# Routing of a mixture of experts: running counts by one scan, constants and last stores moved out of the block, first scale ahead of the second gather

## The chip, the cores and the metric

The kernel runs on one core of a Trainium2 chip. The metric is the device time of one execution in microseconds, as the median of several runs. The core has TensorE (PE, matrix products), VectorE (DVE), ScalarE (ACT), GpSimd (POOL) and SyncE (SP), which in this kernel issues the plain DMAs. The engines run their own instruction streams and meet at semaphores.

## The reference

The whole is a decoder of two layers over `x` (32 x 256 tokens of 256 features) with a context of 32 x 77 x 128. Layer 0: linear attention, a cross-attention of 16 heads, a small mixture of experts. Layer 1: a gated retention, a cross-attention of one head, a mixture of experts. The change touches the last one, cut to its core:

```python
tokens = layer_norm(inputs.reshape(-1, H)) * ln_gamma + ln_beta        # 8192 tokens, H = 256
logits = tokens @ gate_weight.T                                        # E = 8 experts
probs = softmax(logits, axis=-1)
top1 = jnp.argmax(logits, axis=-1)
onehot = jax.nn.one_hot(top1, E, dtype=jnp.int32)
rank_e = jnp.cumsum(onehot, axis=0) - onehot
rank = jnp.sum(rank_e * onehot, axis=-1)
keep = rank < CAPACITY                                                 # 512
weight = jnp.take_along_axis(probs, top1[:, None], axis=-1)[:, 0]
# kept tokens: gelu(token @ wi[e]) @ wo[e], weighted; all tokens: residual, then a norm without parameters
```

## The kernel before

Tokens lie 128 to a tile (partition = token in the tile), 64 tiles. `program` (L2429 on) runs stages one after the other; each is a `Block`, in which every engine has its own list of instructions, and the next block starts when all engines have finished theirs.

Stage A (`linear_attention`, L19) opens the kernel: SP loads the inputs, POOL copies each batch for TensorE (L75), DVE copies the products out (L189).

Stage E (`cross_attention_and_tokens`, L1625) is the second cross-attention. It leaves the router's `logits` and `tok_scale` in SBUF. ScalarE writes, for each batch, `fin` (what a token gives that no expert takes) and `res` (the token as the experts need it). SP stores them by groups of four batches, `res` to the DRAM tensor `x5_d` (L1712) and `fin` to `out` (L1713), and waits for all stores at the end of the block (L1715).

Stage G (`route`, L2023) makes the table of which token goes to which slot of which expert. POOL writes number rows by iota (L2083 to L2086) and clears the gather buffer `xg` (L2087). DVE turns the numbers to floats (L2141 to L2145), scales the logits and finds the one-hot (L2146 to L2154), the probability and its three bfloat16 parts (L2156 to L2165). TensorE multiplies the one-hot by a triangle, `ps_in` (how many tokens of the same tile stand before, L2101), and by ones, `ps_tot` (totals of each tile, L2102). DVE makes running sums over the 64 tiles by doubling, six pairs of a copy and an addition (L2171, L2172), subtracts the totals (L2174), adds, picks and reduces to a rank for each token (L2175 to L2177). The counts are tile-major, [tile, expert]. Then for each tile DVE compares the rank with 0..511 (L2182, eight buffers in turn) and TensorE multiplies the match by `content`, five products that POOL makes once the one-hot and the parts are there (L2091), into `ps_place` (L2107). DVE reads off the table (L2190 to L2197). SP meanwhile loads the weights of experts 0 and 1 (L2019, L2020).

Stage H (`moe_ffn`, L2200) runs the eight experts with two buffers. POOL issues the gathers of 4 x 128 tokens from `x5_d` (L2269), after a copy of the slots (L2264) and a wait for it, and the scatters to `out` (L2283); it also makes the scale of each norm (`norm_scale`, L2254, L2257). DVE makes the statistics (L2378, L2383), applies them (L2387) and adds the expert's output (L2398). TensorE transposes (L2312) and does the two layers (L2319, L2331). POOL's order at the start, written by hand:

```python
gather(0, 0, 0)
gather(1, 1, 1)
norm_scale(0, EPS)
```

Of the kernel before, what the change touches and what calls it, by code (L numbers as in the profile page):

```python
# [11 lines left out]
P = 128  # L12
# [6 lines left out]
def linear_attention(nc, res, ident, x_in, wthT, wphT, wgT, prefetch):  # L19
# [7 lines left out]
    with ExitStack() as ctx:  # L27
# [27 lines left out]

        block = ctx.enter_context(nc.Block())
# [14 lines left out]
        def _(pool):  # L71
# [4 lines left out]

            pool.wait_ge(x_loaded, 16)
# [108 lines left out]
        def _(dve):  # L186
# [7 lines left out]

            copy_tp(0, 0)
# [1429 lines left out]
def cross_attention_and_tokens(nc, res, ident, ones, ctxT, w, w_loaded, logits, tok_scale, gate_bias, gammaT, betaT, gateT, x5_d, out):  # L1625
# [6 lines left out]
    with ExitStack() as ctx:  # L1632
# [39 lines left out]
        fin = sb("fin", [P, B, NT, D])  # L1672
# [34 lines left out]
        @block.sync  # L1707
        def _(sp):
            for g in range(B // GROUP):
                group = slice(g * GROUP, (g + 1) * GROUP)  # L1710
                sp.wait_ge(x5_ready, (g + 1) * GROUP)
                sp.dma_start(x5_d.rearrange("(b t p) d -> p b t d", p=P, t=NT)[:, group], res[:, group]).then_inc(x5_out, 16)  # L1712
                sp.dma_start(out.rearrange("b (t p) d -> p b t d", p=P)[:, group], fin[:, group]).then_inc(fin_out, 16)  # L1713
            for s in (x5_out, fin_out):
                sp.wait_ge(s, B // GROUP * 16)  # L1715
# [147 lines left out]
        def _(act):  # L1863
# [24 lines left out]
            def x5_apply(b):  # L1888
                act.wait_ge(minus_ready, b + 1)
                for t in range(NT):  # L1890
                    nc.scalar.activation(fin[:, b, t], res[:, b, t], ACT.Identity, scale=scale_n[:, 1, t:t + 1], bias=minus[:, 1, t:t + 1])
# [131 lines left out]
def route(nc, ones, logits, tok_scale, gate_bias, before, table, capacity, xg, prefetch):  # L2023
# [12 lines left out]
    with ExitStack() as ctx:  # L2036
# [6 lines left out]
        no_i = sb("no_i", [P, E], I32)  # L2043
        no = sb("no", [P, E])
        no8 = sb("no8", [P, E])
# [4 lines left out]
        onehot = sb("onehot", [P, NTILE, E])  # L2050
# [4 lines left out]
        run = [sb(f"run{i}", [P, NTILE, E]) for i in range(2)]  # L2055
        tot = sb("tot", [P, NTILE, E])
        offset = sb("offset", [P, NTILE, E])
        ahead = sb("ahead", [P, NTILE, E])
        rank = sb("rank", [P, NTILE])
        rank_i = sb("rank_i", [P, capacity], I32)  # L2060
        rank_no = sb("rank_no", [P, capacity], mybir.dt.float16)
        tile_i = sb("tile_i", [P, NTILE], I32)
        place_i = sb("place_i", [P, NTILE], I32)
        part = sb("part", [P, PARTS, NTILE])
# [9 lines left out]
        ps_in = ctx.enter_context(nc.psum_tensor("G_ps_in", [P, NTILE, E], F32))  # L2074
# [478 lines left out]
```

## Time and profile before

| | us |
|---|---|
| median of 3 runs (lowest, highest) | 2552.14 (2550.23, 2553.39) |
| the profiled execution: time | 2550.59 |
| its span, first to last instruction | 2548.7 |
| mean granted clock of TensorE | 0.962 of full |
| busy: PE / PE weight load | 2292.9 / 1551.3 |
| busy: DVE / ACT / POOL | 1550.5 / 1144.7 / 879.6 |

The page cuts the span into 40 slices of 63.7 us; a digit is the busy share in tenths, and the line of the clock is what the throttle granted of full speed. Stage G with the stores before it falls mostly into the slice with the 3:

```profile
PE   8998999999999998889999999999999699639996
PEclk9999999999999999989999999999999799859998
```

In the answers below, "idle before" in square brackets is the time in which the engine stood before the instruction, and what ended it. A line with "xN" merges N instructions that follow each other.

### The profile page before, as it was taken

The numbers are of one execution on the slowest core, as the hardware profiler recorded it, in microseconds if no ns is written. First come the engines' busy times: TensorE is split into PE (matmuls) and PEld (weight loads), VectorE is DVE, ScalarE is ACT, GpSimd is POOL, SyncE is SP. The second block draws the span as 40 slices with busy tenths as digits, with TensorE's granted clock in tenths as the row PEclk, the third lists the DMA queues.
The fourth block names the chain that finished last, engine by engine and source line by source line (L and its number), as shares of the span: only waits on it lengthen the run. The fifth ranks groups of instructions, "written<-read, shape, count | busy, mean of one in ns | idle before, by whom it ended". The sixth has DMA issues, their size and how long they took to land. (4 is left out here: it accounts for less than half of the span.)

```text
span 2548.7 us, 55118 instructions
## 1 busy us (share of the span) xinstructions
PE 2292.9 (90%) x20584; PEld 1551.3 (61%) x20584; DVE 1550.5 (61%) x3362; ACT 1144.7 (45%) x2461; POOL 879.6 (35%) x1263
## 2 busy tenths in 40 slices
PE   8998999999999998889999999999999699639996
PEld 6765666666666665546566666665666477526664
DVE  1227777777778776556666666666666477562222
ACT  3333333333433332226666666666666277602221
POOL 1111111010101110004666656656665367532342
PEclk9999999999999999989999999999999799859998
DMA  5100000000000000220000000000000022222330
GB/s 155 55 1 2 1 0 0 0 0 0 0 0 0 0 0 1 71 82 1 0 0 0 0 0 0 0 0 0 0 0 1 1 66 99 99 80 66 113 105 27
DMA packets 53286, 65.32 MB, mean 26 GB/s; under 512 B 6257, under 2 KB 46150, under 8 KB 53240
## 3 DMA queue, kind: packets, MB, share of 16 engines
q1 hardware_dynamic: 50168, 56.60, 6.9%
q0 software_dynamic: 3072, 8.07, 1.0%
q8 instruction: 32, 0.52, 0.1%
q14 instruction: 14, 0.11, 0.0%
HBM read 44.01 MB, written 20.97 MB: 25 GB/s over the span
## 5 line engine op out<-in xcount | busy, mean ns | idle before, releaser
L369 PE MATMUL B_ps_s<-B_xk,B_xT 128*32 128x308 f32 x4096 | 285.1, 424 | 12.8 <-ACT B_xk L504 12.8
L390 PE MATMUL B_ps_m<-B_wo,B_oT 128*128 128x256 f32 x1024 | 239.5, 387 | 2.1 <-ACT B_oT L523 2.1
L1513 DVE TENSOR_TENSOR D_att<-D_ps_s,D_dexp 128x1024 f32<-128x1024 f32 x128 | 154.5, 1207 | 130.3 <-ACT D_dexp L1331 124.0
L1083 POOL TENSOR_SCALAR_AFFINE_SELECT D_att<-D_att 128x1024 f32<-128x1024 f32 x128 | 140.1, 1094 | 258.0 <-DVE D_att L1513 258.0
L491 ACT ACTIVATE B_prob<-B_prob 128x616 f32<-128x616 f32 x128 | 92.9, 726 | 300.5 <-DVE B_prob L602 300.5
L390 PEld LDWEIGHTS B_ps_m<-B_wo,B_oT 128*128 128x128 f32 x1024 | 190.5, 191 | 52.4 <-ACT B_oT L523 18.2
L369 PEld LDWEIGHTS B_ps_s<-B_xk,B_xT 128*32 128x32 f32 x4096 | 125.2, 109 | 147.8 <-issue 26.1
L600 DVE TENSOR_REDUCE B_mx<-B_ps_s 128x8 f32<-128x616 f32 x128 | 101.1, 790 | 151.3 <-PE B_ps_s L369 151.3
L285 POOL TENSOR_TENSOR B_veps<-B_mv,eps 128x2 f32<-128x2 f32 x32 | 6.2, 194 | 537.3 <-DVE B_mv L584 537.3
L1091 POOL TENSOR_TENSOR D_orms<-D_oms,D_half 128x32 f32<-128x32 f32 x32 | 174.0, 5439 | 2.7
L1182 PE MATMUL D_ps_s<-D_q2T,D_kT 32*128 32x256 f32 x1024 | 145.8, 400 | 6.7 <-DVE D_att L1513 3.6
L1331 ACT ACTIVATE D_dexp<-D_ps_e 128x1024 f32<-128x1024 f32 x128 | 132.6, 1036 | 9.8 <-PE D_ps_e L1174 9.4
L618 DVE STREAM_TRANSPOSE B_pT<-B_prob 128x384 f32<-128x384 f32 x256 | 132.8, 557 | 4.4
L1369 ACT ACTIVATE D_q2T<-D_ps_f,D_head_mask 128x256 f32<-128x256 f32 x128 | 53.7, 470 | 175.4 <-PE D_ps_f L1158 175.4
L1135 PE MATMUL D_ps_f<-D_wqk,D_xT 128*128 128x512 f32 x256 | 128.1, 624 | 0.8 <-ACT D_xT L1335 0.8
L1135 PE MATMUL D_ps_f<-D_wvg,D_xT 128*128 128x512 f32 x256 | 125.1, 612 | 0.0
L504 ACT ACTIVATE B_xk<-B_ps_m 128x462 f32<-128x462 f32 (+1 forms) x192 | 86.5, 516 | 75.7 <-PE B_ps_m L346 75.7
L612 DVE TENSOR_TENSOR B_prob<-B_prob,B_rinv 128x616 f32<-128x616 f32 x128 | 117.2, 916 | 4.4
L608 DVE TENSOR_REDUCE B_rsum<-B_prob 128x8 f32<-128x616 f32 x128 | 100.5, 785 | 28.5 <-ACT B_prob L491 28.5
L1182 PEld LDWEIGHTS D_ps_s<-D_q2T,D_kT 32*128 32x128 f32 x1024 | 89.9, 184 | 44.7 <-issue 23.7
L2319 PE MATMUL H_ps_h<-H_tokT,wi 128*128 128x512 f32 x256 | 113.3, 601 | 1.6 <-ACT H_tokT L2359 1.6
L2331 PE MATMUL H_ps_d<-wo,H_hT 128*128 128x256 f32 x512 | 113.0, 379 | 0.0
(313 smaller groups left out, 5040.9 us busy)
## 6 DMA issues: line engine op xcount, KB each, us to landing
res<-in_x SPq DMA_DIRECT2D x16, 512.0 KB, 3.5
x_d<-res SPq DMA_DIRECT2D x8, 1024.0 KB, 4.5
out<-E_fin SPq DMA_DIRECT2D x8, 1024.0 KB, 7.1
wi<-in_L_ffn_wi SPq DMA_DIRECT2D x8, 1024.0 KB, 5.2
wo<-in_L_ffn_wo SPq DMA_DIRECT2D x8, 1024.0 KB, 7.6
C_wgu<-in_L_ffn_gate_up SPq DMA_DIRECT2D x8, 512.0 KB, 3.6
C_wdn<-in_L_ffn_down_proj SPq DMA_DIRECT2D x8, 256.0 KB, 2.8
B_wqT<-in_L_xattn_WqT SPq DMA_DIRECT2D x1, 1024.0 KB, 11.5
```

The lines of the kernel that those rows point to most:

```text
L369: last = nc.tensor.matmul(ps_s[u % 2][q * G:(q + 1) * G, g, 0:HQ * S], xT[:, par, k, (2 * u + g) * G:(2 * u + g + 1) * G], xk[:, par, k].r ...
L390: last = nc.tensor.matmul(ps_m[:, bank, 0:D], oT[:, m, t * P:(t + 1) * P], wo[:, m], start=m == 0, stop=m == MT - 1)
L612: nc.vector.tensor_tensor(p, p, rinv[:, u].unsqueeze(2).to_broadcast([P, 2 * HQ, S]), ALU.mult).then_inc(prob_ready, 1)
L618: last = nc.vector.transpose(pT[:, :, :, tok].rearrange("p a h j -> p h a j"), prob[:, u % 2, g].rearrange("p h (a j) -> p h a j", j=G))
L1083: nc.gpsimd.affine_select(out=att[:, n % 2], in_=att[:, n % 2], compare_op=ALU.is_ge, fill=0.0, base=0, pattern=[[0, HT], [1, P]], channel ...
L1091: nc.gpsimd.tensor_tensor(orms[:], oms[:], half32[:], ALU.pow).then_inc(orms_ready, 1)
L1135: last = nc.tensor.matmul(ps_f[bank][:], xT[:, k, t * P:(t + 1) * P], w[:, k], start=k == 0, stop=k == KD - 1)
L1182: last = nc.tensor.matmul(ps_s[:, bank, hf * T:(hf + 1) * T], kT[rows, c, hf], q2T[rows, c, hf].rearrange("p e i -> p (e i)"), start=True, ...
L1331: nc.scalar.activation(dexp[:, n % 2], ps_e[:].rearrange("p a n -> p (a n)"), ACT.Exp).then_inc(exp_ready, 1)
L1513: nc.vector.tensor_tensor(att[:, n % 2].rearrange("p h i -> p (h i)"), ps_s[:].rearrange("p a n -> p (a n)"), dexp[:, n % 2], ALU.mult).th ...
L2319: last = nc.tensor.matmul(ps_h[m % 2][:], wi[:, u, k, m * P:(m + 1) * P], tokT[:, k], start=k == 0, stop=k == KD - 1)
L2331: last = nc.tensor.matmul(ps_d[t // 2][:, t % 2], hT[:, m, t * P:(t + 1) * P], wo[:, u, m], start=m == 0, stop=m == MI - 1)
```

## The change

`RouterNumbers` holds the number rows and the mask of the scan; it is filled in stage A. The totals are laid out expert-major, and one scan with a mask that is zero at each expert's first tile gives the running sums with the tile's own total in them; the triangle from the host has 1 subtracted everywhere, so `ps_in` takes that total off again. The stores of the last four batches have buffers and semaphores of their own, which POOL waits for in stage H. In stage H the slots of experts 0 and 1 are read from the table, and the scale of expert 0 stands ahead of gather 1.

```diff
@@ linear_attention: POOL, then DVE
+            router.numbers(nc).then_inc(numbers, 1)
             pool.wait_ge(x_loaded, 16)
...
+            dve.wait_ge(numbers, 1)
+            router.convert(nc)
             copy_tp(0, 0)
@@ cross_attention_and_tokens
-        fin = sb("fin", [P, B, NT, D])
+        fin = sb("fin", [P, B - GROUP, NT, D])
...
+                late = g == B // GROUP - 1
+                sp.dma_start(x5_d.rearrange("(b t p) d -> p b t d", p=P, t=NT)[:, group], res[:, group])\
+                    .then_inc(x5_late if late else x5_out, 16)
+                sp.dma_start(out.rearrange("b (t p) d -> p b t d", p=P)[:, group], fin_late[:] if late else fin[:, group])\
+                    .then_inc(out_late if late else fin_out, 16)
             for s in (x5_out, fin_out):
-                sp.wait_ge(s, B // GROUP * 16)
+                sp.wait_ge(s, (B // GROUP - 1) * 16)
@@ new class RouterNumbers
+    def numbers(self, nc):
+        nc.gpsimd.iota(self.no_i[:], [[1, self.n_expert]], base=0, channel_multiplier=0)
+        nc.gpsimd.iota(self.rank_i[:], [[1, self.capacity]], base=0, channel_multiplier=0)
+        nc.gpsimd.iota(self.where_i[:, 0], [[1, self.n_tile]], base=0, channel_multiplier=0)
+        return nc.gpsimd.iota(self.where_i[:, 1], [[0, self.n_tile]], base=1, channel_multiplier=1)
+
+    def convert(self, nc):
+        nc.vector.tensor_copy(self.rank_no[:], self.rank_i[:])
+        nc.vector.tensor_copy(self.where[:], self.where_i[:])
+        nc.vector.tensor_copy(self.no[:], self.no_i[:])
+        nc.vector.tensor_scalar(self.no8[:], self.no_i[:], float(self.n_expert), None, ALU.add)
+        nc.vector.memset(self.go_on[:, :, 0:1], 0.0)
+        nc.vector.memset(self.go_on[:, :, 1:self.n_tile], 1.0)
@@ route: POOL
-            nc.gpsimd.iota(no_i[:], [[1, E]], base=0, channel_multiplier=0).then_inc(consts, 1)
-            nc.gpsimd.iota(rank_i[:], [[1, capacity]], base=0, channel_multiplier=0).then_inc(consts, 1)
-            nc.gpsimd.iota(tile_i[:], [[1, NTILE]], base=0, channel_multiplier=0).then_inc(consts, 1)
-            nc.gpsimd.iota(place_i[:], [[0, NTILE]], base=1, channel_multiplier=1).then_inc(consts, 1)
             nc.gpsimd.memset(xg[:], 0.0)
             pool.wait_ge(onehot_ready, 1)
-            pool.wait_ge(parts_ready, 1)
             for k in range(PARTS):
-                nc.gpsimd.tensor_tensor(content[:, :, k * E:(k + 1) * E], onehot[:],
-                                        part[:, k].unsqueeze(2).to_broadcast([P, NTILE, E]), ALU.mult).then_inc(content_ready, 1)
+                if k == 2:
+                    pool.wait_ge(parts_ready, 1)
+                of = where[:, k] if k < 2 else part[:, k - 2]
+                nc.gpsimd.tensor_tensor(content[:, :, k * E:(k + 1) * E], by_tile(onehot),
+                                        of.unsqueeze(2).to_broadcast([P, NTILE, E]), ALU.mult).then_inc(content_ready, 1)
@@ route: TensorE (by_tile swaps the two free axes, flat joins them)
-            nc.tensor.matmul(ps_in[:], before[:], onehot[:], start=True, stop=True)
-            nc.tensor.matmul(ps_tot[:], ones[:], onehot[:], start=True, stop=True).then_inc(counted, 1)
+            nc.tensor.matmul(flat(ps_tot), ones[:], flat(onehot), start=True, stop=True).then_inc(totals, 1)
+            nc.tensor.matmul(flat(ps_in), before[:], flat(onehot), start=True, stop=True).then_inc(counted, 1)
@@ route: DVE
-            dve.wait_ge(consts, 4)
-            nc.vector.tensor_copy(rank_no[:], rank_i[:])
-            nc.vector.tensor_copy(part[:, 0], tile_i[:])
-            nc.vector.tensor_copy(part[:, 1], place_i[:])
-            then(nc.vector.tensor_copy(no[:], no_i[:]))
-            nc.vector.tensor_scalar(no8[:], no[:], float(E), None, ALU.add)
...
-            nc.vector.tensor_tensor(onehot[:], per_expert(no), per_tile(first), ALU.is_equal).then_inc(onehot_ready, 1)
+            nc.vector.tensor_tensor(by_tile(onehot), per_expert(no), per_tile(first), ALU.is_equal).then_inc(onehot_ready, 1)
...
+            dve.wait_ge(totals, 1)
+            then(nc.vector.tensor_tensor_scan(flat(run), flat(router.go_on), flat(ps_tot), 0.0, ALU.mult, ALU.add))
             dve.wait_ge(counted, 1)
-            then(nc.vector.tensor_copy(tot[:], ps_tot[:]))
-            then(nc.vector.tensor_copy(run[0][:], tot[:]))
-            k, i = 1, 0
-            while k < NTILE:
-                nc.vector.tensor_copy(run[1 - i][:, 0:k], run[i][:, 0:k])
-                then(nc.vector.tensor_tensor(run[1 - i][:, k:], run[i][:, k:], run[i][:, 0:NTILE - k], ALU.add))
-                k, i = 2 * k, 1 - i
-            then(nc.vector.tensor_tensor(offset[:], run[i][:], tot[:], ALU.subtract))
-            then(nc.vector.tensor_tensor(ahead[:], ps_in[:], offset[:], ALU.add))
+            then(nc.vector.tensor_tensor(ahead[:], ps_in[:], run[:], ALU.add))
             then(nc.vector.tensor_tensor(ahead[:], ahead[:], onehot[:], ALU.mult))
-            then(nc.vector.tensor_reduce(rank[:], ahead[:], AX.X, ALU.add))
+            then(nc.vector.tensor_reduce(rank[:], by_tile(ahead), AX.X, ALU.add))
@@ moe_ffn: gather
-                pool.wait_ge(staged, e + 1)
-                pool.sem_inc(seen)
+                if n is None:
+                    pool.wait_ge(staged, e + 1)
+                    pool.sem_inc(seen)
                 for i in range(TI):
+                    of = slots[:, u, i, 0:1] if n is None else table[:, n * TI + i, 0:1]
...
+            pool.wait_ge(x5_late, 16)
             gather(0, 0, 0)
+            norm_scale(0, EPS)
             gather(1, 1, 1)
-            norm_scale(0, EPS)
+            pool.wait_ge(out_late, 16)
@@ kernel
-    arrays["before"] = (row < col).astype(np.float32)
+    arrays["before"] = (row < col).astype(np.float32) - 1
```

## Rows read from the trace of the kernel before

**Rows 1.** The page: busy time (share of span) x instructions, by engine

```profile
PE 2292.9 (90%) x20584; PEld 1551.3 (61%) x20584; DVE 1550.5 (61%) x3362; ACT 1144.7 (45%) x2461; POOL 879.6 (35%) x1263
```

**Rows 2.** Times by stretch: last stores, placement, first expert

```profile
core 0: us, PE busy (x) PEld busy (x) DVE busy (x) ACT busy (x) POOL busy (x), PEclk, DMA share, GB/s
2223.00:2231.00 8.00, 0.00 (x0) 0.00 (x0) 0.00 (x0) 0.00 (x0) 0.05 (x1) 0.50 0.79 262
2255.00:2272.00 17.00, 15.24 (x256) 12.42 (x256) 16.64 (x64) 0.00 (x0) 0.00 (x0) 0.50 0.00 1
2290.00:2309.00 19.00, 17.37 (x40) 8.10 (x39) 3.17 (x12) 6.91 (x10) 1.61 (x3) 0.81 0.00 1
```

**Rows 3.** Waits of TensorE in the expert loop: us in total, times, longest

```profile
PE H_ps_x L2312 <- DVE H_ng L2387: 6.1, 6, 1.3
```

**Rows 4.** SyncE: its wait, and its issues in time (start, duration, queue, line)

```profile
SPq L1715 <- DMA out<-E_fin: 6.5, 1, 6.5
...
2223.36 0.59 SPq L1713 DMA_DIRECT2D out<-E_fin  x1
2230.94 0.37 SPq L2019 DMA_DIRECT2D wi<-in_L_ffn_wi  x1
```

**Rows 5.** In order of time: end of stage E, constants, first logits

```profile
2221.86 1.08 ACT L1893 ACTIVATE res<-res,E_minus,E_scale_n 128x256 f32<-128x256 f32 x2
...
2231.90 1.99 DVE L2141 CAST G_rank_no<-G_rank_i 128x512 f16<-128x512 int32 x1 [11.08 <-POOL G_place_i L2086]
...
2234.28 0.68 DVE L2146 TENSOR_TENSOR logits<-logits,tok_scale 128x512 f32<-128x512 f32 x1
```

**Rows 6.** In order of time: one-hot, counts, weights, content, match

```profile
2239.22 0.69 DVE L2154 TENSOR_TENSOR G_onehot<-G_no,G_first 128x512 f32<-128x512 f32 x1
...
2239.97 2.08 PE L2101 MATMUL G_ps_in<-G_onehot,before 128*128 128x512 f32 x2 [25.55 <-DVE G_onehot L2154]
...
2241.84 1.92 PE L2102 MATMUL G_ps_tot<-G_onehot,ones 128*128 128x512 f32 x2
...
2242.29 0.22 DVE L2165 TENSOR_TENSOR G_part<-G_rest,G_head 128x64 f32<-128x64 f32 x1
2242.66 6.40 POOL L2091 TENSOR_TENSOR G_content<-G_onehot,G_part 128x512 bf16<-128x512 f32 x5 [9.05 <-DVE G_part L2165]
...
2254.75 16.89 DVE L2182 TENSOR_SCALAR G_match<-G_rank_no,G_rank 128x512 bf16<-128x512 f16 x64
```

**Rows 7.** In order of time: gathers, statistics and scale of expert 0

```profile
2274.89 1.29 POOL L2269 DMA_INDIRECT xg<-x_d,H_slots  x1 [0.99 <-POOL H_slots L2264]
...
2283.50 0.38 DVE L2383 BATCH_NORM_AGGREGATE H_mv<-H_st 128x2 f32<-128x6 f32 x4
...
2285.09 1.00 POOL L2269 DMA_INDIRECT xg<-x_d,H_slots  x1 [0.30 <-issue]
2286.16 0.25 POOL L2254 TENSOR_SCALAR H_veps<-H_mv 128x4 f32<-128x4 f32 x1
```

**Rows 8.** The page: DMA issues by line, KB each, us to landing

```profile
wo<-in_L_ffn_wo SPq DMA_DIRECT2D x8, 1024.0 KB, 7.6
```

**Rows 9.** In order of time: first work of POOL and VectorE in stage A

```profile
7.08 1.17 POOL L75 COPY A_xn<-res 128x512 f32<-128x512 f32 x2 [5.64 <-DMA res<-in_x]
...
11.72 0.42 DVE L189 COPY A_tp<-A_ps_tp 128x256 f32<-128x256 f32 x1 [11.72 <-PE A_ps_tp L100]
```

**Rows 10.** Groups by line and form: busy us, mean ns | idle before

```profile
L2171 DVE COPY G_run<-G_run 128x32 f32<-128x32 f32 x1 | 0.9, 933 | 0.0
L2171 DVE COPY G_run<-G_run 128x64 f32<-128x64 f32 x1 | 0.2, 195 | 0.0
L1540 DVE RECIPROCAL D_eg<-D_eg 128x512 f32<-128x512 f32 x32 | 107.3, 3353 | 1.1
L299 POOL COPY B_ctx_k<-ctxT 128x154 f32 x15 | 12.7, 845 | 0.8 <-PE B_ps_m L337 0.8
L299 POOL COPY B_ctx_k<-ctxT 128x154 f32<-128x154 f32 x1 | 0.3, 312 | 0.2 <-POOL B_prob L313 0.2
```

More of the change, by code:

```diff
@@ L2020, in load_experts, with __init__, sb, route @@
     sp.dma_start(wo[:, u], wo_d[e].rearrange("(k p) n -> p k n", p=P)).then_inc(w_in[u], 16)
-def route(nc, ones, logits, tok_scale, gate_bias, before, table, capacity, xg, prefetch):
+class RouterNumbers:
+    def __init__(self, nc, ctx, n_tile, n_expert, capacity):
+        def sb(name, shape, dt=F32):
+            return ctx.enter_context(nc.sbuf_tensor("R_" + name, shape, dt))
+        self.no_i = sb("no_i", [P, n_expert], I32)
+        self.rank_i = sb("rank_i", [P, capacity], I32)
+        self.where_i = sb("where_i", [P, 2, n_tile], I32)
+        self.no = sb("no", [P, n_expert])
+        self.no8 = sb("no8", [P, n_expert])
+        self.rank_no = sb("rank_no", [P, capacity], mybir.dt.float16)
+        self.where = sb("where", [P, 2, n_tile])
+        self.go_on = sb("go_on", [P, n_expert, n_tile])
+        self.run = sb("run", [P, n_expert, n_tile])
+        self.n_tile, self.n_expert, self.capacity = n_tile, n_expert, capacity
+    def numbers(self, nc):
[10 more added lines that the diff above has]
+        nc.vector.memset(self.go_on[:, :, 1:self.n_tile], 1.0)
+def route(nc, ones, logits, tok_scale, gate_bias, before, table, capacity, xg, router, prefetch):
     NTILE, E = logits.shape[1], logits.shape[2]
@@ L2041, in sem @@
             return ctx.enter_context(nc.semaphore("G_" + name))
[L2043 to L2045 removed]
+        no, no8, rank_no, where, run = router.no, router.no8, router.rank_no, router.where, router.run
         top = sb("top", [P, NTILE])
@@ L2054, in route @@
         prob = sb("prob", [P, NTILE])
[L2055 to L2058, printed above, removed]
+        ahead = sb("ahead", [P, E, NTILE])
         rank = sb("rank", [P, NTILE])
[L2060 to L2064, printed above, removed]
+        part = sb("part", [P, PARTS - 2, NTILE])
         weight = sb("weight", [P, NTILE])
@@ L2197, in _, with moe_ffn @@
             nc.vector.tensor_tensor(slots[:, :, :, 1].bitcast(F32), weight2[:], w2, ALU.add)
-def moe_ffn(nc, ident, half, gammaT, betaT, table, x5_d, xg, wi, wo, w_in, wi_d, wo_d, out, capacity):
+def moe_ffn(nc, ident, half, gammaT, betaT, table, x5_d, xg, wi, wo, w_in, wi_d, wo_d, out, x5_late, out_late, capacity):
     E, _, I = wi_d.shape
@@ L2488, in program @@
             clear_used_semaphores(nc)
-            cross_attention_and_tokens(nc, res, ident, ones, ctxT, w5, w5_loaded, logits, tok_scale, gate_bias, gammaT, betaT, gateT, x5_d, out)
+            cross_attention_and_tokens(nc, res, ident, ones, ctxT, w5, w5_loaded, logits, tok_scale, gate_bias, gammaT, betaT, gateT, x5_d,
+                                       fin_late, x5_late, out_late, out)
         wi_d, wo_d = i["L1_ffn_wi"], i["L1_ffn_wo"]
@@ L2500, in prefetch_experts @@
                 load_experts(sp, wi, wo, w_in, wi_d, wo_d, e, e)
-        route(nc, ones, logits, tok_scale, gate_bias, before, table, CAPACITY, xg, prefetch_experts)
-        moe_ffn(nc, ident, half, gammaT, betaT, table, x5_d, xg, wi, wo, w_in, wi_d, wo_d, out, CAPACITY)
+        route(nc, ones, logits, tok_scale, gate_bias, before, table, CAPACITY, xg, router, prefetch_experts)
+        moe_ffn(nc, ident, half, gammaT, betaT, table, x5_d, xg, wi, wo, w_in, wi_d, wo_d, out, x5_late, out_late, CAPACITY)
 CAPACITY = 512
```

39 lines of the change are left out of this document (23 added, 16 removed).

## The prediction

> **What bounds the kernel now.** I read the page first, then the times and granted clock by stretch, then the queue waits of SyncE, then the order of time from the last stores to the first expert. TensorE is busy for 90% of the span [rows 1], so only a stretch in which it stands can give much. There is one: between the end of the second cross-attention (stage E) and the first expert it has no work at all from 2223 to 2231, and in the routing it works on small placement products at half of its clock [rows 2]. All of that stretch is one chain in series, and it moves the end of the kernel one to one, because everything behind it hangs on the first expert. In the expert loop behind it TensorE waits only 6.1 us in six pieces [rows 3]; the change leaves that loop's order alone, so I take it as moved and not as changed.
>
> The chain has these links. SyncE has issued the last two stores at 2223.36 + 0.59 = 2223.95 and then waits 6.5 us for the last of them [rows 4]; ScalarE, the last of the compute engines, was done at 2222.94 [rows 5]. The next block starts 0.49 us after that wait, at 2230.94 [rows 4]. VectorE converts constants until 2234.28, computes logits to one-hot until 2239.91, weights until 2242.51, waits for the counts, makes running sums and ranks, and starts the 64 match instructions at 2254.75 [rows 5, 6]. They take 16.89 us [rows 6], the table is made, and the first gather starts at 2274.89 [rows 7]. Its data are normalised, but POOL takes up the scale only at 2286.16, after the gathers of expert 1 [rows 7].
>
> **The change part by part**, in times of the trace of before.
>
> The wait for the last stores. It moves to POOL: the rows for the gathers ahead of gather 0, those of the output ahead of the expert loop. The first gather comes tens of microseconds after the issue and the store takes 7.1 us (2223.36 to about 2230.45, from the wait that ends it) [rows 4], so both waits are passed at once; behind them on POOL are the gathers and the loop, which nobody reaches earlier. Nothing else is late at 2223.95 [rows 5]. With the same 0.49 us between blocks the routing starts at 2224.44 instead of 2230.94: 6.5 us gone. SyncE now sends the four weight loads while the stores are in flight, behind them in its queue. A 1 MB load of this kind lands in 7.6 us [rows 8]; even four of them one after the other, 30 us, behind the store's end at 2230.5, are there by 2261, and the first expert's products begin after 2270 by the sum below. Cost nothing.
>
> The constants. Four iotas go from 2230.94 to 2231.90, when VectorE's cast is released by the last of them, and the conversions run until 2234.28 [rows 4, 5]. VectorE then starts on the logits at once, so 3.3 us go. The same 1.0 us on POOL and 2.4 us on VectorE (twice that with the two new memsets) come to the first stage, where POOL has no input before 7.08 and VectorE none before 11.72 [rows 9]. Nothing is late there: cost nothing, and without that cover at most 5 us.
>
> So the one-hot is ready 5.63 us (2234.28 to 2239.91) behind 2224.5, at 2230.13.
>
> Weights. In before they take another 2.60 us, to 2242.51 [rows 6]. The change lets POOL start two of its five content products as soon as the one-hot is there, and these now lie beside VectorE's small copies and casts. What that costs the rows show: a copy of 32 elements beside POOL's content took 0.93 us, as did two smaller ones ahead of it, and one of 64 elements after it 0.195 us [rows 10]. That is 0.73 us for each copy that meets a POOL product. Two meet one (the first product ends about 2231.5, the second about 2232.8; after that POOL waits for the weights): 2230.13 + 2.60 + 2 x 0.73 = 2234.19. The end without any collision is 2232.73.
>
> Counts. TensorE's two pairs of products go from 2239.97 to 2243.76 [rows 6], so 3.79 us from the one-hot: 2234.0, now before VectorE asks. The totals alone, now first, are there 2 us earlier. They cost nothing.
>
> Running sums. Between the totals and the match VectorE had a wait and 18 instructions; now it has the scan, an addition, a product and a reduction. No row shows a scan. The bounds for 512 elements are a plain two-input instruction, 0.69 us, and the slowest element rate of VectorE, the reciprocal with 3.35 us [rows 6, 10]; it is nearest in kind to the first (one multiply and add an element, like the other routing steps), so I take 0.69. With gaps of 0.03: 2234.19 + 0.05 + 0.69 = 2234.93, and three more at 0.72 give 2237.10. One of these or the first match meets a content product: 0.73 more, 2237.83. The Trainium skill says (DVE: opcode table, instruction layouts, handler registers and perf-mode slots, section Datapath and trigger behaviour) that the built-in scan feeds back backwards in the pipe and runs at half throughput. As an estimate from that page a scan of 512 elements would take some 1.2 us, and the sum would end 0.5 us later.
>
> The match starts at 2237.83 instead of 2254.75: 16.92 us gone, the 9.8 of wait and constants in it. POOL's content ends at 2234.19 + 0.15 + 3 x 1.28 = 2238.2, or 2238.9 with a collision (five took 6.40 us, 1.28 each [rows 6]). TensorE needs it before it places, but VectorE has eight match buffers, so at 16.89 / 64 = 0.264 us each it stops only after 2.1 us, at 2239.9. Hidden by 1.0 us.
>
> The gathers. The copy's own wait goes from ahead of gather 0. The first gather began 0.99 us behind the copy [rows 7], most of it the issue itself; between nothing and 0.5 us, I take 0.25. The scale of expert 0 now stands ahead of gather 1. Its statistics are ready at 2283.50 + 0.38 = 2283.88 [rows 7]; with 0.19 to POOL it starts at 2284.07 instead of 2286.16: 2.09 us. Gather 1 comes later by the 1.7 us of the scale and is needed only when TensorE has done more than half of expert 0; at 2309, some 20 us after its first product, it had done the first layer and no more [rows 2]. But its first issue (1.0 us each, [rows 7]) may now lie beside the four normalising instructions of VectorE, and no row shows the two together: between 0 and 1.0 us, I take 0.3.
>
> **Sum:** 16.92 + 0.25 + 2.09 - 0.3 = 18.96 us. The profiled execution took 2550.59 us around its span of 2548.7; 2550.59 - 18.96 = 2531.6. The median of the three runs is 1.55 us above that execution, so against the median it is 2533.2. I forecast 2533.
>
> **Rivals.**
> *POOL's content gets slower and holds the match* (15%). It now reads the one-hot with a step of 64 elements, and more beside VectorE. For it: a POOL copy of 154 elements took 0.31 us alone and 0.85 us on average beside VectorE [rows 10], so 0.53 more an instruction is possible. Against it: the five of before ran beside VectorE too, at 1.28 us. With 1.81 us each the first two end at 2233.9, the weights at 2235.0, the last three at 2240.6, and the match, which cannot start beside them, is there 2.8 us later: 2536. The Trainium skill (GPSIMD Engine Reference, section Performance pitfalls for Q7 kernels) states that reading SBUF with a step of more than 8 bytes costs half as much again an element. Applied here it would give 1.9 us for each product and nearly the same time; no run here shows that it holds for built-in instructions.
>
> *The start of the routing is bound by something else* (9%): the 6.5 us hid what the engines need before the new block. The trace can't show it, because nothing ran there. For it: the new block now starts while the DMA engines are full, as they were (share 0.79) in the idle stretch [rows 2]. Against it: the 0.49 us between wait and block. It gives back up to 6.5 us: 2539.7.
>
> *The change does nothing measurable* (3%): the waits are passed on and the loop's period absorbs the shift. Then 2552. Against it: the loop starts with the first expert and has no fixed end.
>
> *Slower: the clock* (3%). At 2223 to 2231 and at 2255 to 2272, the placement, TensorE is granted 0.50, its lower level of 1.2 GHz, and in 2290 to 2309 on average 0.81 [rows 2]; with 1.0 after the rise, (1 - 0.81) x 19 / 0.5 = 7.2 us of that stretch are still at the lower level. A routing that is 13 us shorter might change when the higher level comes back in the experts. Each microsecond at the lower level costs half a microsecond; the gain is lost when it lasts 38 us longer, and with 60 us it would be 2533 + 30 = 2563. Placement in before did not raise the clock, so there is little for it to lose.
>
> **How the numbers follow.** The forecast has 70%. Its own range is 2529.5 (own time of the profile, no collision: 2531.6 - 3 x 0.73 = 2529.4) to 2537 (median, with the first rival's 2.8 and the scale's gain partly lost). To leave out no more than 2 in 10, it reaches to the second rival: 2529.5 to 2540. A difference of about 0.2%, 5 us, is what a measurement of this kernel can tell from none. Faster by more: 70 + 15 + 9 = 94%; within it 3%; slower 3%.
>
> **What would show it.** In the profile after: SyncE's wait of 6.5 us gone, and the first logits instruction about 0.5 us behind the last store's issue; one-hot to match 7.7 us instead of 14.8; a scan of 0.7 us (1.2 by the page); one or two casts of 0.9 us among the weights; content products of 1.28 us; POOL's scale some 0.2 us behind VectorE's statistics and gather 1 behind it; the expert loop with its old period. The prediction is wrong if the first logits instruction is late with nothing before it, if match instructions stop behind content, or if the first expert's products take clearly more than before.

## The result

The changed kernel takes 2534.8 us (median of 4 runs, 2532.91 to 2534.86), the kernel before in the same runs 2552.76 us: ratio 0.9928, 95% interval 0.9911 to 0.9945. Timed again with the experiments it took 2535.57 against 2554.64 us, ratio 0.9926 (0.9910 to 0.9942). The forecast was 2533. The profiled execution took 2534.86 us around its span. The page of it:

```profile
span 2532.9 us, 55103 instructions
PE 2296.7 (91%) x20584; PEld 1552.4 (61%) x20584; DVE 1544.5 (61%) x3349; ACT 1145.2 (45%) x2461; POOL 880.3 (35%) x1263
```

No engine's busy time tells of the gain: against [rows 1] VectorE worked 6 us less and TensorE 4 more. It lies between the last stores and the first expert, in waits and in a chain that one engine at a time works on. In order of time, the end of stage E and the start of the routing after (start us, duration us, engine or queue, line):

```profile
2224.86 0.36 SPq L1717 DMA_DIRECT2D x_d<-res  x1
2225.26 0.58 SPq L1719 DMA_DIRECT2D out<-fin_late  x1
...
2226.38 0.69 DVE L2176 TENSOR_TENSOR logits<-logits,tok_scale 128x512 f32<-128x512 f32 x1 [3.66 <-PEq L1636]
```

The last store is issued at 2225.26 + 0.58 = 2225.84, and 0.54 us later the first logits instruction runs. In before it was 10.33 us, from 2223.95 to 2234.28 [rows 4, 5]. The same stretch as [rows 6], from the one-hot to the match:

```profile
2231.33 1.02 DVE L2184 TENSOR_TENSOR G_onehot<-R_no,G_first 128x512 f32<-128x512 f32 x1
...
2232.40 2.08 PE L2137 MATMUL G_ps_tot<-G_onehot,ones 128*128 128x512 f32 x2 [16.08 <-DVE G_onehot L2184]
2232.43 2.63 POOL L2127 TENSOR_TENSOR G_content<-G_onehot,R_where 128x512 bf16<-128x512 f32 x2 [4.28 <-DVE G_onehot L2184]
...
2233.48 0.33 DVE L2189 TENSOR_SCALAR G_weight<-G_prob 128x64 f32<-128x64 f32 x1
2233.85 1.26 DVE L2190 CAST G_head<-G_weight 128x64 bf16<-128x64 f32 x1
...
2235.85 0.22 DVE L2195 TENSOR_TENSOR G_part<-G_rest,G_head 128x64 f32<-128x64 f32 x1
2235.98 1.21 DVE L2197 TENSOR_TENSOR_SCAN R_run<-R_go_on,G_ps_tot 128x512 f32<-128x512 f32 x1
2236.14 4.40 POOL L2127 TENSOR_TENSOR G_content<-G_onehot,G_part 128x512 bf16<-128x512 f32 x3 [1.08 <-DVE G_part L2195]
2237.23 0.69 DVE L2199 TENSOR_TENSOR G_ahead<-G_ps_in,R_run 128x512 f32<-128x512 f32 x1
2237.95 1.37 DVE L2200 TENSOR_TENSOR G_ahead<-G_ahead,G_onehot 128x512 f32<-128x512 f32 x1
2239.36 1.16 DVE L2201 TENSOR_REDUCE G_rank<-G_ahead 128x64 f32<-128x512 f32 x1
2240.55 4.56 DVE L2206 TENSOR_SCALAR G_match<-R_rank_no,G_rank 128x512 bf16<-128x512 f16 x17
```

Five lengths stand out from the plain 0.2 us of a cast and 0.69 us of 512 elements: the cast with 1.26, the scan with 1.21, the product with 1.37, the one-hot with 1.02, though POOL is idle beside it, and the reduction with 1.16. POOL's content ends at 2240.54, just as the match starts. The 1.26 us end at 2235.11, and POOL's second product ended at 2235.06 (2232.43 + 2.63); the section on u_scan comes back to this. The same stretch as [rows 7], the start of expert 0:

```profile
2260.39 1.29 POOL L2295 DMA_INDIRECT xg<-x_d,table  x1 [0.68 <-issue]
...
2268.98 0.38 DVE L2411 BATCH_NORM_AGGREGATE H_mv<-H_st 128x2 f32<-128x6 f32 x4
2269.56 0.25 POOL L2278 TENSOR_SCALAR H_veps<-H_mv 128x4 f32<-128x4 f32 x1 [3.97 <-DVE H_mv L2411]
...
2271.33 1.54 DVE L2415 TENSOR_SCALAR H_ng<-xg,H_mv,H_rstd 128x256 f32<-128x256 f32 x4 [1.97 <-POOL H_rstd L2281]
2271.61 1.16 POOL L2295 DMA_INDIRECT xg<-x_d,table  x1 [0.18 <-issue]
2272.92 1.97 PE L2340 MATMUL H_ps_x<-ident,H_ng 128*128 128x128 f32 x8 [15.10 <-DVE H_ng L2415]
...
2276.52 16.90 PE L2347 MATMUL H_ps_h<-H_tokT,wi 128*128 128x512 f32 x32 [1.63 <-ACT H_tokT L2387]
```

POOL takes up the scale 0.20 us after the statistics (2268.98 + 0.38) and no longer after a second set of gathers. The expert loop behind is as it was: TensorE's waits there, to compare with the 6.1 us of [rows 3], are

```profile
PE H_ps_x L2340 <- DVE H_ng L2415: 5.9, 6, 1.1
```

To read all runs I cut the span at two marks: the issue of the last store of `x5_d` by SyncE, and TensorE's first transpose of expert 0. The middle part holds the whole change:

| run | last store issued at | middle part | transpose to end | us, median (runs) |
|---|---|---|---|---|
| before | 2222.96 | 66.41 | 259.33 | 2552.76 (4) |
| before, again | 2226.95 | 66.42 | 259.13 | 2554.64 (8) |
| after | 2224.86 | 48.06 | 259.98 | 2534.80 (4) |
| after, again | 2225.31 | 48.07 | 260.52 | 2535.57 (4) |
| u_store | 2223.02 | 54.53 | 258.65 | 2539.24 (4) |
| u_const | 2227.01 | 51.81 | 259.68 | 2537.40 (4) |
| u_scan | 2224.00 | 53.91 | 258.69 | 2538.83 (4) |
| u_norm | 2223.09 | 49.30 | 259.31 | 2534.38 (4) |
| v_late | 2223.33 | 49.01 | 258.66 | 2533.14 (1) |
| v_tile | 2222.19 | 47.48 | 259.53 | 2531.18 (1) |
| v_split | 2223.09 | 46.98 | 259.93 | 2531.80 (4) |
| v_warm | 2227.02 | 53.04 | 256.24 | 2533.70 (4) |
| v_warm8 | 2220.28 | 48.04 | 259.38 | 2536.41 (4) |
| v_all | 2225.36 | 46.43 | 258.91 | 2534.45 (5) |

The middle part repeats within 0.01 us in two traces of each kernel, while the first part, 2220 to 2227 us, moves by 7 us with no change in it that could do so. So the experiments are read from the middle part. The 95% intervals of the ratios are some 4 us wide to each side, and an effect below that is not to be seen in the times.

### The profile page after: what moved, and what is told of

It reads as the page before. It is cut to its first block and busy times, and to the rows that moved or that the text cites. A ratio compares the mean times of both kernels' runs of the same rounds, so it can differ in the third digit from the quotient of the medians.

```text
span 2532.9 us, 55103 instructions
## 1 busy us (share of the span) xinstructions
PE 2296.7 (91%) x20584; PEld 1552.4 (61%) x20584; DVE 1544.5 (61%) x3349; ACT 1145.2 (45%) x2461; POOL 880.3 (35%) x1263
```

## The experiments

All are the changed kernel with an edit, but for the two repeats.

### Each part undone: u_store, u_const, u_scan, u_norm

```diff
# u_store
             for s in (x5_out, fin_out):
                 sp.wait_ge(s, (B // GROUP - 1) * 16)
+            sp.wait_ge(x5_late, 16)
+            sp.wait_ge(out_late, 16)
```

> The changed kernel with one part undone: SyncE waits again at the end of stage E for the stores of the last four batches. Measured between the issue of the last store of x5_d and TensorE's first transpose of expert 0 (66.41 us before, 48.06 us after). Theory (the parts add up, and the store's wait was the only thing late there): the first logits instruction comes 8.0 us behind that issue instead of 1.52, everything behind it keeps its lengths, the interval is 54.5 us and the time about 6.5 us over the changed kernel, 2541. Rival (the start is partly bound by something else, so less than the wait was gained): the interval grows by 3 us or less.

Measured: 54.53 us, to the expected 54.5. From its trace, in order of time:

```profile
2231.00 0.37 SPq L2029 DMA_DIRECT2D wi<-in_L_ffn_wi  x1
...
2231.03 0.69 DVE L2178 TENSOR_TENSOR logits<-logits,tok_scale 128x512 f32<-128x512 f32 x1 [10.15 <-PEq L1636]
```

The first logits instruction is 8.01 us behind the issue of 2223.02, and 1.52 in the changed kernel. Nothing was hidden behind the wait: the second rival of the prediction falls. The time, 2539.24, is 4.4 us over 2534.80 and not 6.5: in the trace the parts ahead and behind, 2223.02 and 258.65, happened to be short.

```diff
# u_const: iotas to route's POOL list, conversions to route's DVE list
+            router.numbers(nc).then_inc(numbers, 1)
             nc.gpsimd.memset(xg[:], 0.0)
...
+            dve.wait_ge(numbers, 1)
+            then(router.convert(nc))
             then(nc.vector.tensor_tensor(logits[:], logits[:], per_tile(tok_scale), ALU.mult))
```

> The changed kernel with one part undone: the iotas and conversions stand in the routing block again, ahead of the first logits instruction, the two memsets of the scan's mask with them. Theory: 1.0 us of iotas and 2.4 to 3.0 us of conversions in series (the wide cast waits for POOL's clearing of the gather buffer, as before), so the interval from the last store's issue to the first transpose is 48.06 + 3.4 to 4.0 = 51.5 to 52.1 us, and the time 2538 to 2539. Rival (the block starts late anyway while the stores fill the DMA engines, and the constants hide under that): the interval grows by less than 1.5 us.

Measured: 51.81 us, 3.75 more. From its trace, in order of time:

```profile
2229.46 1.98 DVE L2052 CAST R_rank_no<-R_rank_i 128x512 f16<-128x512 int32 x1 [4.59 <-POOL R_where_i L2049]
...
2232.30 0.69 DVE L2176 TENSOR_TENSOR logits<-logits,tok_scale 128x512 f32<-128x512 f32 x1
```

The cast has its 1.98 us as in [rows 5]; in stage A of the changed kernel the same cast, with POOL idle, took 0.43 us. So 1.55 us of what the constants cost came from POOL's clearing of the gather buffer beside it (2229.36 to 2231.16). The 3.75 us are some 0.45 more than the constants cost in before (3.31 us, from 11.32 - 8.01), as the two memsets of the scan's mask, which before did not have, lie there too.

```diff
# u_scan
-            then(nc.vector.tensor_tensor_scan(flat(run), flat(router.go_on), flat(ps_tot), 0.0, ALU.mult, ALU.add))
+            then(nc.vector.tensor_copy(runs[0][:], ps_tot[:]))
+            k, i = 1, 0
+            while k < NTILE:
+                nc.vector.tensor_copy(runs[1 - i][:, :, 0:k], runs[i][:, :, 0:k])
+                then(nc.vector.tensor_tensor(runs[1 - i][:, :, k:], runs[i][:, :, k:], runs[i][:, :, 0:NTILE - k], ALU.add))
+                k, i = 2 * k, 1 - i
```

> The changed kernel with the scan replaced by the doubling of before (one copy and six pairs of copy and addition), in the expert-major layout. Theory (this work is in series with the match): 0.7 + 6.7 us in place of the scan's 1.21, less the collision of the product behind it (0.7), since POOL's content has ended by then: one-hot to match 8.20 + 5.5 = 13.7 us, interval 53.6 us, time about 2540. Rival (the match is held by POOL's content in any case, which ended at the same moment as the match began): growth of 3 us or less.

Measured: 53.91 us, 5.85 more, and 14.04 from one-hot to match; 53.6 was expected. From its trace, in order of time:

```profile
2235.28 4.95 POOL L2128 TENSOR_TENSOR G_content<-G_onehot,G_part 128x512 bf16<-128x512 f32 x3 [1.08 <-DVE G_part L2196]
...
2237.27 1.20 DVE L2201 COPY G_runs<-G_runs 128x16 f32<-128x16 f32 x1
...
2239.07 1.20 DVE L2201 COPY G_runs<-G_runs 128x32 f32<-128x32 f32 x1
...
2243.75 0.69 DVE L2206 TENSOR_TENSOR G_ahead<-G_ahead,G_onehot 128x512 f32<-128x512 f32 x1
2244.48 1.01 DVE L2207 TENSOR_REDUCE G_rank<-G_ahead 128x64 f32<-128x512 f32 x1
```

A collision costs 1.00 us here (1.20 against 0.20) where [rows 10] had 0.73. It has no fixed price: a small copy or cast that meets one of POOL's products ends just behind that product. The copy above ends at 2240.27 and POOL's last product at 2240.23, and so it is with the other two copies here (0.03 us behind each), with the three of before (0.03 to 0.04 us) and with the cast of 1.26 us in the changed kernel (0.05 us). Where it starts within the product and how long the product is make the price, and POOL's products have become longer. With POOL done, the product is back at 0.69 us and the reduction at 1.01: of their 1.37 and 1.16 in the changed kernel 0.68 and 0.15 are POOL's.

```diff
# u_norm
             gather(0, 0, 0)
-            norm_scale(0, EPS)
             gather(1, 1, 1)
+            norm_scale(0, EPS)
```

> The changed kernel with the scale of expert 0 behind gather 1 again. Theory: POOL takes up the scale when it has issued gather 1, 2.1 us later than now, and the normalising instructions lose their collision with the gather's issue (0.15 us): interval 48.06 + 1.9 = 50.0 us, time about 2537. Rival (the first transpose waits for something else, such as the data of expert 0): interval unchanged.

Measured: 49.30 us, 1.24 more instead of 1.9. From its trace, POOL in order of time:

```profile
2263.82 0.20 POOL L2288 COPY H_slots<-table 128x8 int32<-128x8 int32 x1
2264.18 1.02 POOL L2295 DMA_INDIRECT xg<-x_d,table  x1 [0.16 <-issue]
...
2269.18 0.25 POOL L2278 TENSOR_SCALAR H_veps<-H_mv 128x4 f32<-128x4 f32 x1
```

Between the copy and the first issue of gather 1 there are 0.16 us; in before, where POOL waited for the copy, it was 0.85. Even in the old order POOL would thus have come to the scale 0.7 us sooner: that part of the 2.09 belongs to the wait that went. The order gave 1.39 us of it (from the mark to the scale 46.09 us here, 44.70 in the changed kernel), and 0.15 of these went again in the normalising instructions beside the gather's issue (1.54 us, and 1.38 here).

The four undone parts add to 6.47 + 3.75 + 5.85 + 1.24 = 17.31 us. The copy's waits were not undone by themselves; the traces show 0.31 us less ahead of gather 0 (3.25 against 2.94 us from the end of the match to the first gather) and the 0.71 ahead of gather 1. The sum is 18.33 of the 18.35 us that went. That it closes so well is luck: u_const counts 0.45 us too much (the memsets), and u_scan about as much too little, for it does not bring back the second copy of the totals, their subtraction and VectorE's wait for the counts, nor take away the collisions and steps that only the changed kernel has. The layout and the early content have experiments of their own below.

### What POOL's content costs: v_late

```diff
+            pool.wait_ge(parts_ready, 1)
             for k in range(PARTS):
-                if k == 2:
-                    pool.wait_ge(parts_ready, 1)
```

> The changed kernel, but POOL starts all five content products only when the parts of the weights are ready, as before the change; everything else as changed. It tells what the collisions between POOL's products and VectorE cost. Theory (a cast waits for the product that runs, and a match too): the casts fall from 0.33 and 1.26 us to 0.20 each, one-hot to parts 2.60 us instead of 3.72; but POOL is at work 2.6 us longer, beside the ranks and the first matches, so the match sequence gets longer by 1.5 to 2.3 us and the interval from the last store's issue to the first transpose of expert 0 is 48.5 to 49.3 us (48.06 in the changed kernel). Rival (only the casts pay, the match has slack in its eight buffers): 47.0 us.

Measured: 49.01 us. From its trace, in order of time:

```profile
2231.95 0.20 DVE L2188 TENSOR_SCALAR G_weight<-G_prob 128x64 f32<-128x64 f32 x1
2232.18 0.20 DVE L2189 CAST G_head<-G_weight 128x64 bf16<-128x64 f32 x1
...
2237.89 8.30 DVE L2205 TENSOR_SCALAR G_match<-R_rank_no,G_rank 128x512 bf16<-128x512 f16 x23
```

The casts are back at 0.20 us and the match begins 1.13 us sooner (14.56 instead of 15.69 behind the mark), but 23 matches need 8.30 us instead of the 6.1 that 0.264 each gives, and from the first match to the reading of the table it is 19.47 us instead of 17.31. The first match alone, and the products that POOL has in work beside it:

```profile
2236.07 4.45 POOL L2126 TENSOR_TENSOR G_content<-G_onehot,G_part 128x512 bf16<-128x512 f32 x3
...
2237.89 1.44 DVE L2205 TENSOR_SCALAR G_match<-R_rank_no,G_rank 128x512 bf16<-128x512 f16 x1
```

It starts just behind the start of a product (2237.84) and ends 0.15 us behind its end (2239.18); the second match, 1.42 us, does the same with the last product, and the third has its usual length. So the 2.2 us are two matches that waited for POOL, and not VectorE's buffers running out. Beginning content early costs the casts 1.1 us and spares the match 2.2: the change's order is the better one by 0.95 us.

### What the layout costs: v_tile

```diff
-            nc.tensor.matmul(flat(ps_tot), ones[:], flat(onehot), start=True, stop=True).then_inc(totals, 1)
+            nc.tensor.matmul(ps_tot[:], ones[:], swap(onehot), start=True, stop=True).then_inc(totals, 1)
...
-            nc.vector.tensor_tensor(by_tile(onehot), per_expert(no), per_tile(first), ALU.is_equal).then_inc(onehot_ready, 1)
+            nc.vector.tensor_tensor(onehot[:], per_expert(no), per_tile(first), ALU.is_equal).then_inc(onehot_ready, 1)
...
-            then(nc.vector.tensor_tensor(ahead[:], ps_in[:], run[:], ALU.add))
+            then(nc.vector.tensor_tensor(ahead[:], by_tile(ps_in), by_tile(run), ALU.add))
```

> The changed kernel with the one-hot and the picked counts laid out tile-major; only the counts of TensorE, the scan and its mask stay expert-major. TensorE reads the one-hot with a step of 8 elements, and the addition ahead of the pick reads both inputs with a step of 64. Theory (a step of 64 elements in a VectorE operand costs 0.33 us for 512 elements, whichever instruction has it): the one-hot falls from 1.02 to 0.69 us, the reduction from 1.16 to 0.69 or 0.84, the addition grows from 0.69 to about 1.02: interval 47.5 to 47.7 us. Rival (the longer one-hot and reduction are collisions with POOL, not the step): they keep 1.02 and 1.16 us, and the interval does not fall.

Measured: 47.48 us, 0.58 less. From its trace, in order of time:

```profile
2228.66 0.69 DVE L2187 TENSOR_TENSOR G_onehot<-R_no,G_first 128x512 f32<-128x512 f32 x1
...
2229.44 2.10 POOL L2130 TENSOR_TENSOR G_content<-G_onehot,R_where 128x512 bf16<-128x512 f32 x2 [3.96 <-DVE G_onehot L2187]
...
2233.94 1.03 DVE L2202 TENSOR_TENSOR G_ahead<-G_ps_in,R_run 128x512 f32<-128x512 f32 x1
2235.00 1.54 DVE L2203 TENSOR_TENSOR G_ahead<-G_ahead,G_onehot 128x512 f32<-128x512 f32 x1
2236.57 0.69 DVE L2204 TENSOR_REDUCE G_rank<-G_ahead 128x64 f32<-128x512 f32 x1
```

The step moved to the addition and took its price along: 0.69 to 1.03 there, 1.02 to 0.69 and 1.16 to 0.69 where it left. Two strided operands in one instruction (one of them in PSUM) cost no more than one. POOL's products fell as well: 1.07 us each for unit steps, 1.34 for steps of 64. The rival that called the longer one-hot and reduction collisions falls, but for the reduction's 0.15 us. The steps themselves give only 0.31 of the 0.58 us (0.33 + 0.32 - 0.34). The rest is collisions, which came out otherwise: 0.15 us less in the reduction, 0.30 less in the weights (3.42 us for 3.72), 0.17 more in the product (1.54 for 1.37).

### Ahead of expert 0: v_split, v_warm, v_warm8, v_all

```diff
# v_split: a semaphore for each gather of expert 0, a wait for each statistic
-                                                 ...then_inc(gathered[u], 16)
+                                                 ...then_inc(first_in[i] if n == 0 else gathered[u], 16)
...
                 for t in range(TI):
+                    if tiles is not None:
+                        dve.wait_ge(tiles[t], 16)
                     last = nc.vector.bn_stats(st[:, t], src[:, t])
```

> The changed kernel, but each of the four gathers of expert 0 has a semaphore of its own, and VectorE takes the statistics of each tile as it lands. Theory (three of the four statistics then lie beside the later gathers): 1.0 us less between the first gather and POOL's scale, interval 47.0 us. Rival (the tiles land together, at the end): unchanged at 48.06 us. The time itself should move by too little to be told.

Measured: 46.98 us, 1.08 less; VectorE in its trace:

```profile
2265.56 0.43 DVE L2409 BATCH_NORM_STATS2 H_st<-xg 128x6 f32<-128x256 f32 x1 [0.79 <-DMA xg<-x_d,table]
```

This is the last of the four, each now an instruction of its own behind its own gather; VectorE stood 0.79 us before it, so the earlier three lie beside the gathers. The time, 2531.80, has the ratio 0.9915 (0.9899 to 0.9932) to the kernel before, which overlaps with that of the change: better in the trace, not told apart in the time.

```diff
# v_warm: 20 products (v_warm8: 8) that nobody reads
+            for _ in range(20):
+                nc.tensor.matmul(ps_h[0][:, 0:6 * 77], ones[:], ctxT[:, 0:6].rearrange("p b s -> p (b s)"), start=True, stop=True)
             transpose(0)
```

> The changed kernel with 20 products of 128x128 by 128x462 fp32 that nobody reads, at the start of TensorE's work in stage H, where it waits some 13 us for the first tokens. Theory (TensorE's granted clock rises after it has been at work with fp32 products for some 7 us, as at the start of expert 0, so the first 7 us of expert 0 need not be the slow ones): the clock is at its higher level when expert 0 starts, its eight transposes take 1.0 instead of 1.97 us and its first layer 13.7 instead of 15.4 to 16.9; from the first transpose to the second layer 16.5 instead of 18.8 to 20.3 us, time about 3 us under the changed kernel. Rival (the clock does not rise for them): 20 products at 0.87 us each end 4 us after the tokens are there, and the time is 4 us over the changed kernel.

Measured: middle part 53.04 us, from the first transpose to the second layer 16.48 (20.33 in the changed kernel), time 2533.70. TensorE in order of time, and two stretches with the granted clock as the third number from the right:

```profile
2261.73 18.49 PE L2374 MATMUL H_ps_h<-ctxT,ones 128*128 128x462 f32 x40 [1.73 <-PEq L2077]
2280.06 1.04 PE L2340 MATMUL H_ps_x<-ident,H_ng 128*128 128x128 f32 x8
2282.73 13.97 PE L2347 MATMUL H_ps_h<-H_tokT,wi 128*128 128x512 f32 x32 [1.63 <-ACT H_tokT L2389]
```

```profile
2260.00:2265.00 5.00, 3.27 (x6) 1.57 (x6) 1.25 (x6) 0.00 (x0) 2.31 (x3) 0.50 0.08 24
2265.00:2270.00 5.00, 5.00 (x12) 2.31 (x11) 0.36 (x2) 0.00 (x0) 2.17 (x3) 0.77 0.29 84
```

The clock did go to 2.4 GHz during the idle products, and expert 0 then ran at it: transposes 1.04 us for 1.97, first layer 13.97 for 16.90. But the forty instructions took 18.5 us, ended 5 us behind the tokens, and gave it all back. Here theory and rival were both half right: I had taken each product for one instruction in the price of the low clock. The gain in expert 0 (3.85 us) and the loss ahead of it (4.98) are read from the trace; the time, 2533.70, tells neither.

> The changed kernel with 8 idle fp32 products ahead of expert 0 instead of 20. From the trace with 20: 0.88 us for each of the two instructions of a product until the clock rises, some 6 to 7 us after their start, 0.39 us after it, so the eight end some 10 us after they begin, 2 to 3 us before the tokens are there. Theory (the higher level holds over such a gap): interval 48.06 us as in the changed kernel, from the first transpose to the second layer 16.5 us instead of 18.8 to 20.3, time 3 us less than the changed kernel. Rival (the level falls back in the gap): 18.8 us or more and no gain.

Measured: middle part 48.04 us, first transpose to second layer 19.62; no gain (2536.41, ratio 0.9933, 0.9917 to 0.9949). The same views:

```profile
2254.97 8.59 PE L2374 MATMUL H_ps_h<-ctxT,ones 128*128 128x462 f32 x16 [1.73 <-PEq L2077]
2268.32 1.97 PE L2340 MATMUL H_ps_x<-ident,H_ng 128*128 128x128 f32 x8 [4.76 <-DVE H_ng L2417]
```

```profile
2260.00:2265.00 5.00, 3.56 (x10) 1.43 (x8) 1.78 (x8) 0.00 (x0) 1.03 (x2) 1.00 0.19 52
2270.00:2275.00 5.00, 3.37 (x6) 1.51 (x5) 0.00 (x0) 2.73 (x3) 1.80 (x2) 0.50 0.19 52
```

The clock was up at 2260 and down again at 2270, after 4.76 us without work: the rival, the level falls back in the gap. The gap had been expected at 2 to 3 us; the eight products took 8.59 us and not some 10.

> The changed kernel with eight idle products, a semaphore for each gather of expert 0, and the tile-major one-hot together. Theory (three links of one chain, so they add): interval 48.06 - 1.08 - 0.58 = 46.4 us, first transpose to second layer 16.5 us, together some 4.5 to 5 us under the changed kernel: 2529 to 2530. Rival (the eight products now end too late for the earlier tokens, or the gather's data come together at the end): interval above 47 us, time 2531 or more.

Measured: middle part 46.43 us, as the sum of v_tile and v_split has it (46.40), but 19.04 us to the second layer: after a gap of 2.85 us the clock fell during the transposes (1.42 us). So the part of the theory on the clock failed here as well, and the 2529 to 2530 us with it. The time is 2534.45, ratio 0.9925 (0.9911 to 0.9939). It doesn't beat the change in the time; the best by trace would be v_tile with v_split and no idle products, which was not run.

### The two repeats: again_before, again_after

> The kernel before, a second trace. The issue of the last store of x5_d came at 2222.96, 2224.86, 2223.02, 2227.01, 2224.00, 2223.09 us in six traces whose stages up to there are the same but for three microseconds of work in the first, and the part from the first transpose of expert 0 to the end took 258.65 to 259.98 us. Theory (these two are run to run scatter and no effect of the change): here the issue again within 2222 to 2227.5 and the last part within 258.5 to 260; the interval between them is 66.4 us within 0.2. Rival (the change makes the stages ahead of it 2 us longer): the issue within 0.5 us of 2222.96.

> The changed kernel, a second trace and more times. Theory: interval from the last store's issue to the first transpose 48.06 us within 0.1, the part ahead and the part behind scatter as above, median 2533 to 2535, 18.3 us within 2 under before. Rival (part of the measured gain is scatter): below 16 or above 20.5 us.

Measured: the first rows of the table. The kernel before issued its last store at 2226.95, later than the changed kernel in either trace, so the 1.90 us that the first trace pair differ ahead of the mark are scatter. Two expectations for the changed kernel were missed by little: its last part, 260.52 us, lies above the 258.5 to 260, and its median above the 2533 to 2535. Medians of this set: 2554.64 - 2535.57 = 19.1 us; of the first: 18.0; the middle part: 18.35.

## Why the prediction was right

The forecast, 2533, is 1.8 us under the measured 2534.8, inside its own range. The prediction's sum, 18.96 us, stands against 18.35 in the middle part; by the medians 17.96 and 19.07. The mechanism is the one that was forecast, but that the time came within 2 us is partly luck, as the part ahead of the mark alone moves by 7. Step by step:

- **Store and constants:** 9.8 us predicted, 9.80 measured (11.32 to 1.52 us from the mark to the first logits instruction). Both moved costs were free: stage A's first POOL and VectorE instructions start at 7.09 and 11.73 us, as in [rows 9], and the weights, now behind the stores, made nobody late.
- **One-hot:** no price for the layout was in the sum; it costs 0.33 us.
- **Weights:** two collisions of 0.73 were predicted, 1.46; measured 3.72 - 2.60 = 1.12 us, unevenly (0.13 and 1.06): both instructions ended with the product that they met, and the first met it near its end, the second near its start. A price of 0.73 for each collision is no rule.
- **Counts:** hidden as said; VectorE waited for neither.
- **Scan:** taken at 0.69 from the rows, measured 1.21. This is the term that was most mis-sized. A POOL product ran beside the scan in every trace, so no run shows it alone; but it took 1.21 us whether the products were of 1.34 or of 1.07 us (v_tile), and the addition behind it, which reads PSUM too, took 0.69. The Trainium skill's half throughput (DVE: opcode table, instruction layouts, handler registers and perf-mode slots, section Datapath and trigger behaviour) gave 1.2: by that rule, the trace agrees.
- **Ranks:** 2.17 and one collision of 0.73 predicted. Measured from the scan's end (2237.19) to the match (2240.55): 3.36, with 0.68 of collision in the product and 0.47 in the reduction, of which 0.32 is the step and 0.15 POOL's work.
- **Match:** start 8.20 us behind the one-hot, 7.7 predicted. It was not held (16.9 us as before), but only just: content had ended at 2240.54 and the match began at 2240.55. The prediction let eight buffers hide a content that ends up to 1.0 us behind the match's start. In v_late they hid next to nothing, since the matches themselves waited for POOL's products, the first of them 1.44 us long for the usual 0.35. So with a shorter scan, as predicted, part of the 0.5 us might have been lost again here; no run shows how much.
- **The first rival** is half there: POOL's products did get longer, 1.34 us for 1.07 by the step (v_tile), the last of them 1.81, but not enough to hold the match. The Trainium skill's half as much again (GPSIMD Engine Reference, section Performance pitfalls for Q7 kernels), which it gives for Q7 kernels, is not what this built-in product shows: a quarter more.
- **Gathers and scale:** 0.25 + 2.09 - 0.3 predicted, 0.31 + 2.08 - 0.15 measured. The 2.09 was right as a number and wrong as an attribution: 1.39 us is the order (u_norm), the rest the copy's wait ahead of gather 1, which the prediction had taken for nothing.
- **The clock rival:** it came true on a small scale. Expert 0's first layer took 16.00 us in both traces of before and 16.90 and 16.88 in those of after. In the 20 us from the first transpose on, the granted clock was 0.81 in both of before and 0.76 in both of after: the higher level came later, at a price of 0.9 us behind the middle part that the sum has not. In the single traces of the others without idle products the first layer took 15.41 to 16.69 us and the granted clock was 0.77 to 0.84, so it isn't the shorter routing as such; what decides it stays open. The whole last part, 259.98 and 260.52 for 259.33 and 259.13, lies near the 258.65 to 259.93 of those others.

What made it come out is that the stretch is one chain, nearly everywhere with one engine at work at a time, so that lengths read from the trace add. The errors (scan and steps too cheap by 0.5 + 0.33 + 0.32, weights too dear by 0.34) partly cancel and are all below what the times can tell.

## What to carry to other kernels

Look first for stretches in which no engine is busy: a wait at the end of a block for stores that only a later stage reads costs its full length, and it can be given to the engine that reads them. In a chain in series, price each instruction by its shape and by what POOL does beside it: a cast of 0.2 us that meets a POOL product of 1.34 us ended with it, and so took up to 1.26. When a change is worth less than the scatter of the whole kernel, cut the trace at two fixed events around it: here the part between them repeated to 0.01 us while the part ahead of them moved by 7.

## What the runs showed of the hardware

- A step of 64 fp32 elements in an operand costs VectorE 0.33 us for 512 elements, written (one-hot, 0.69 to 1.02) or read (addition 0.69 to 1.03, reduction 0.69 to 1.01), and only once in the addition, which reads two operands so; POOL's product pays 0.27 us (1.07 to 1.34).
- A VectorE copy or cast of 0.20 us that met a POOL product ended 0.03 to 0.05 us behind that product (u_scan 1.20 us, the changed kernel 1.26, before 0.92 and 0.93), and a match instruction 0.15 us behind it (v_late, 1.44 us).
- A VectorE product of two SBUF operands beside POOL's products took 1.37 us instead of 0.69 (1.17 in v_late, 1.54 in v_tile), and the strided reduction 1.16 instead of 1.01.
- A scan of 512 fp32 elements took 1.21 us on VectorE, beside a POOL product each time; the plain addition of the same size took 0.69.
- TensorE's clock, once at 2.4 GHz, was at 1.2 GHz again after a gap of 4.76 us, and fell during the eight transposes that followed a gap of 2.85 us. The placement products (15.24 us of work in 17, [rows 2]) left it at the lower level, 40 fp32 instructions without a gap brought it up.
